# A third neighbouring pair of denominator sums added on GpSimd in a graph-attention layer

**Profile.** One profiled execution on the slowest core, in us unless ns is written; L12 is line 12 of the kernel. 1 busy time (PEld: TensorE's weight loads), 2 busy tenths in 40 slices (PEclk: granted clock), 3 DMA queues, 4 the chain that ended last, 5 costly groups with the idle time before them and its releaser, 6 DMA issues.

```text
span 4158.1 us, 60746 instructions
## 1 busy us (share of the span) xinstructions
PE 3998.4 (96%) x23172; PEld 1641.1 (39%) x23172; DVE 3172.4 (76%) x3572; ACT 2958.2 (71%) x3650; POOL 3434.6 (83%) x1737
## 2 busy tenths in 40 slices
PE   6799999999999999999999999999999999999996
PEld 3234444344444334434344434344434344333333
DVE  3577777887877877877887877887777877877873
ACT  5577777777777777777777777777777777666662
POOL 4678888888888888888888888888888888888785
PEclk9999999999999999999999999999999999999998
DMA  7643354443633445334553335543354443623300
GB/s 215 208 132 112 102 161 143 132 122 112 167 118 122 132 131 163 109 115 122 162 152 113 109 114 153 162 122 114 104 159 143 130 123 106 162 87 97 92 21 16
DMA packets 441922, 525.90 MB, mean 126 GB/s; under 512 B 22304, under 2 KB 352032, under 8 KB 441632
## 3 DMA queue, kind: packets, MB, share of 16 engines
q1 hardware_dynamic: 441632, 522.02, 42.6%
HBM read 404.50 MB, written 117.44 MB: 126 GB/s over the span
## 4 chain that ended last, share of the span: by engine, by line
PE 81%; DVE 7%; ACT 4%; issue 3%; POOL 3%; DMA 0%; DVEq 0%; SPq 0%; POOLq 0%; ACTq 0%
PE slot L800 20%; PE ctx_ps L831 19%; PE bank L862 11%; PE den_ps L814 10%; PE bank L871 9%; DVE probs L1201 4%; PE bank L767 3%; PE bank L845 3%; PE bank L747 3%; ACT slot L1107 3%; PE bank L775 2%; POOL pairs L1501 2%; DVE ctxT L1225 1%; POOL pairs L1508 1%; DVE mask L1184 1%
## 5 line engine op out<-in xcount | busy, mean ns | idle before, releaser
L1201 DVE TENSOR_TENSOR probs<-slot,mask 128x1024 f32<-128x1024 f32 x2048 | 2468.4, 1219 | 797.2 <-ACT slot L1107 722.8
L1501 POOL TENSOR_TENSOR pairs<-probs 128x1024 f32<-128x1024 f32 x1024 | 2400.8, 2365 | 554.3 <-DVE probs L1201 433.2
L1107 ACT ACTIVATE slot<-slot 128x1024 f32<-128x1024 f32 x2048 | 2060.4, 1011 | 1070.2 <-PE slot L800 1065.0
L800 PE MATMUL slot<-q_stack,k_stack 128*128 128x512 f16 x4096 | 1219.5, 382 | 62.7 <-DVE probs L1201 52.7
L831 PE MATMUL ctx_ps<-probs,v_sb 128*32 128x512 f32 x8192 | 1081.4, 600 | 0.0
L800 PEld LDWEIGHTS slot<-q_stack,k_stack 128*128 128x128 f16 x4096 | 306.1, 97 | 1171.9 <-DVE probs L1201 679.7
L862 PE MATMUL bank<-yT,w_sb 128*128 128x512 f32 x1024 | 518.3, 600 | 1.0 <-ACT yT L1056 1.0
L871 PE MATMUL bank<-w_sb,mlp 128*128 128x256 f32 x2048 | 517.6, 384 | 0.0
L814 PE MATMUL den_ps<-pairs,ones 128*32 128x512 f32 x3584 | 472.1, 605 | 3.6 <-POOL pairs L1501 3.6
L871 PEld LDWEIGHTS bank<-w_sb,mlp 128*128 128x128 f32 x2048 | 381.4, 190 | 155.2 <-issue 53.3
L831 PEld LDWEIGHTS ctx_ps<-probs,v_sb 128*32 128x32 f32 x8192 | 204.0, 109 | 520.9 <-issue 489.4
(11 more groups left out here) (105 smaller groups left out, 2335.3 us busy)
## 6 DMA issues: line engine op xcount, KB each, us to landing
adj_cols<-in_adj SPq DMA_DIRECT2D x256, 512.0 KB, 3.9
adj_rows<-in_adj SPq DMA_DIRECT2D x256, 512.0 KB, 4.5
qk_dram<-mlp SPq DMA_DIRECT2D x64, 512.0 KB, 4.2
q_stack<-qk_dram SPq DMA_DIRECT2D x256, 128.0 KB, 5.6
k_stack<-qk_dram SPq DMA_DIRECT2D x56, 512.0 KB, 7.7
yT<-in_x SPq DMA_DIRECT2D x33, 512.0 KB, 5.4
qk_dram<-mlp SPq DMA_DIRECT2D x64, 256.0 KB, 2.5
y<-h_dram SPq DMA_DIRECT2D x32, 512.0 KB, 4.6
```

The lines of the kernel that those rows point to most:

```text
L800: mm = pe.matmul(slots[half][:, e, :], k_stack[:, h, kt * P:(kt + 1) * P], q_stack[:, h, :], start=True, stop=True)
L1107: act.activation(slots[half][:], slots[half][:], ACT.Exp, scale=EXP_SCALE) \
L1201: dve.tensor_tensor(probs[:, s % PR, 2 * half:2 * half + 2, :], slots[half][:], mask[:, at:at + 1, :].to_broadcast([P, 2, T]), ALU.mult).t ...
L1501: gp.tensor_tensor(pairs[:, m % 2, heads], probs[:, a, heads], probs[:, a + 1, heads], ALU.add) \
```

**Starting point.**

- time, median of 3: 4162.71 us (4162.35 to 4163.02)
- profiled execution: its time, its span: 4159.89 us, 4158.1 us
- granted TensorE clock, mean: 0.992
- busy: TensorE matmul, VectorE, ScalarE, GpSimd: 96%, 76%, 71%, 83%
- chain that ended last: PE 81%, DVE 7%, ACT 4%, issue 3%, POOL 3%
- denominator sums on TensorE (L814): 3584 instructions, 472.1 us busy, mean 605 ns
- pair additions on GpSimd (L1501): 1024, 2400.8 us busy, mean 2365 ns

**Computes.**

```python
h = jnp.maximum(_layernorm(x, axis=-1), 0.0)            # x: (8, 2048, 256) f32, adj: (8, 2048, 2048) int32
allowed = (adj > 0) | (jnp.swapaxes(adj, 1, 2) > 0) | eye
q, k, v = heads of (h @ Wqkv.T + bqkv)                  # 8 heads of 32
scores = jnp.where(allowed[:, None], einsum('bhqd,bhkd->bhqk', q * scale, k), -jnp.inf)
attn = jax.nn.softmax(scores, axis=-1)
ctx = einsum('bhqk,bhkd->bhqd', attn, v)
h = _layernorm(h + ctx @ Wo.T + bo, ln1_g, ln1_b)
ff = jax.nn.relu(h @ W1.T + b1) @ W2.T + b2
out = x + _layernorm(h + ff, ln2_g, ln2_b)
```

**Change tried.** The group of four steps r = 4 is treated as r = 5 and 6 are: after pair 9, GpSimd adds pair 8 and pair 9, in two halves, and TensorE makes one sum at step 24 where it made two, at steps 20 and 22. In GpSimd's list quad 4 stands right behind pair 9 (place (9, 2)), ahead of what already stood there.

```diff
-QUADS = {"pool": (5, 6), "dve": ()}
+QUADS = {"pool": (4, 5, 6), "dve": ()}
...
-POOL_AT = {"z_pow": (0, 0), "diag0": (0, 0), "zg": (2, 0), "zo": (2, 0), "diag1": (2, 1), "res": (3, 0),
+POOL_AT = {"quad4": (9, 2), "quad5": (11, 2), "quad6": (13, 2), "z_pow": (0, 0), "diag0": (0, 0), "zg": (2, 0), "zo": (2, 0), "diag1": (2, 1), "res": (3, 0),
            "low_Q": (3, 1), "y_pow": (3, 1), "diag2": (4, 1), "low_K": (5, 0), "diag3": (5, 2), "diag4": (7, 1),
-           "x1a": (7, 2), "x1b": (8, 0), "x_pow": (9, 2), "diag5": (10, 0), "quad5": (11, 2), "diag6": (12, 0),
-           "quad6": (13, 2), "diag7": (14, 1), "x2": (15, 0)}
+           "x1a": (7, 2), "x1b": (8, 0), "x_pow": (9, 2), "diag5": (10, 0), "diag6": (12, 0),
+           "diag7": (14, 1), "x2": (15, 0)}
...
-              "diag1": (7, 2), "diag2": (8, 2), "diag3": (9, 1), "low_Q": (9, 2), "diag4": (11, 0),
+              "diag1": (7, 2), "diag2": (8, 2), "diag3": (9, 1), "quad4": (9, 2), "low_Q": (9, 2), "diag4": (11, 0),
```

**Estimate beforehand.** The prediction took TensorE, 81% of the chain and without a gap in steps 20 to 28, as the bound: 4162.7 - 27.5 (one sum less a unit) + 15 (waits near step 20 and at step 28) = 4150 us, range 4132 to 4170.

**Effect.** The edit hardly moved the run time (+0.42%).

| kernel | median | ratio to before, 95% interval |
|---|---|---|
| before, same chip | 4162.53 us | |
| changed | 4180.3 us (4178.65 to 4181.1) | 1.0042 [1.0029, 1.0055] |

A forecast was written before the change was run, and what follows sets the result against it.

The forecast's parts named there:

- a sum costs about 0.86 us wherever it stands: TensorE, steps 20 to 24: two sums removed, one added, so one less in each of 32 units saves 27.5 us.
- 0.12 us for VectorE near step 20: Near step 20, where VectorE is nearly the later one: 0.12 us lost in each unit, 3.8 us.
- The hold through GpSimd: Pair 11 waits for step 24's sum, delaying pair 12 for step 28: 0.1 us in 24 units, 1.1 us in eight.
- The 1.1 us of diagonal work: GpSimd before pair 12, in a quarter of the units: shows as a wait of 1.1 us in eight units, 8.8 us.
- GpSimd's added time itself: GpSimd, before pair 11: two more additions a unit, 4.7 us, 151 us in all; most fits into a 3.6 us wait.
- its slightly high terms for the added sum and for step 28: Step 24's sum costs about 0.86 us; step 28's wait for pair 12 costs 2.4 + 8.8 us over all units.
- The rival that the prediction named: VectorE's context work holds TensorE at step 20, pair 12 holds step 28 by 1.5 us: 4183 us; slower by over 0.2%: 0.15.

**Why the prediction was wrong.**

The prediction was 4150 us, 12.5 us faster; the kernel took 4180.3 us, 17.8 us slower. Below, a sum is TensorE's addition of one of GpSimd's buffers over the partitions, a pair is GpSimd's addition of the masked scores of two steps, and a quad that of two pairs; the work has 32 units of 32 steps.

**The main cause: the removed sums were priced at their time on the chain, and TensorE could not use that time.** The prediction said that a sum costs about 0.86 us wherever it stands, so that two fewer would bring TensorE to step 24 up to 1.72 us earlier, less 0.12 us for VectorE near step 20. That step failed. The traces give 0.53 us for the sum at step 20 and 0.2 us for that at step 22. With TensorE's half of the change alone (two sums out, one put in at step 24, nothing added on GpSimd, so that one pair is missing from the denominators) the scores of step 24 started 0.73 us earlier, the added sum then cost 0.84 us, and the kernel took 4174.1 us against 4162.6 us. With the sum of step 22 alone left out, and its pair with it, the time fell by 0.17% (0.9983 [0.9973, 0.9992]), and a unit by 0.20 us. So two sums worth 0.73 us together were exchanged for one that costs 0.84 us, and no gain was left on TensorE. The slowdown itself is then +0.11 us a unit from this exchange, +0.30 us from step 28, which waits for a late pair of GpSimd, and +0.14 us from an instruction of VectorE that GpSimd holds up, both told below.

The reason is the round from the scores of a step (0.6 us) through ScalarE's exponential (1.02 us) and VectorE's mask (1.24 us) to the next step's scores, with the gaps between them 3.05 us from start to start. At step 22 TensorE's own work, with the sum, filled 3.26 us; without it the step falls to 3.05 us and TensorE waits, 0.58 us in the kernel with TensorE's half alone. At step 20 VectorE is behind with the transposes and the reciprocal of the denominators, and the scores of step 21 wait for it. At step 24 TensorE's work had just filled the round (3.05 us), so that every bit of a sum put there lengthens it: 3.89 us. The chain of the kernel before named TensorE without a gap in all of these steps. This was read as "time taken off TensorE is time gained", but a chain shows the last to arrive, not how close the next one was. How close it was stood in the timeline of the kernel before. These are the masks of the first halves of steps 20, 22 and 24 (each cut out by a narrow window), and behind each the scores that need it:

```profile
2056.14 1.19 DVE L1201 TENSOR_TENSOR probs<-slot,mask 128x1024 f32<-128x1024 f32 x1
2057.92 0.60 PE L800 MATMUL slot<-q_stack,k_stack 128*128 128x512 f16 x2
...
2064.33 1.23 DVE L1201 TENSOR_TENSOR probs<-slot,mask 128x1024 f32<-128x1024 f32 x1 [2.21 <-ACT slot L1107]
2065.82 0.61 PE L800 MATMUL slot<-q_stack,k_stack 128*128 128x512 f16 x2
...
2071.38 1.23 DVE L1201 TENSOR_TENSOR probs<-slot,mask 128x1024 f32<-128x1024 f32 x1 [1.00 <-ACT slot L1107]
2072.66 0.60 PE L800 MATMUL slot<-q_stack,k_stack 128*128 128x512 f16 x2
```

The scores start 0.59, 0.27 and 0.06 us behind the end of the mask (means of units 2 to 26). Scores that do wait for a mask start 0.06 us behind it in the changed kernel, so the room was 0.53, 0.21 and 0.00 us. That is what leaving out the sums of steps 20 and 22 brought (0.53 and 0.20 us), and why the one put into step 24 was paid in full.

**The hold through GpSimd was right in mechanism and near in size.** The prediction said that pair 11 must wait for the sum of step 24, so that pair 12 ends when VectorE wants it for step 28, with 0.1 us lost in ordinary units and 1.1 us in eight units with diagonal work, 11 us in all. With TensorE's half alone a unit lost another 0.29 us against the kernel before at steps 28 and 29 (0.1 us in most units, 0.75 us in every fourth), 9 us in all. It had no added work on GpSimd, so the late sum makes this hold. The 1.1 us of diagonal work was too high: its two instructions took 0.54 us together, as in this row of the kernel before, and such a unit lost 0.75 us.

```profile
1952.68 0.54 POOL L1446 TENSOR_SCALAR_AFFINE_SELECT adj_rows<-adj_rows 128x128 int32<-128x128 int32 x2
```

**GpSimd's added time itself was rightly called nearly free, with one part left out.** 151 us of work were forecast to fit in; the busy time grew by 157 us, and work of nearly that length put behind pair 9, with TensorE's sums left as they were, left the time where it was (ratio 1.0000 [0.9991, 1.0010]). Left out was that the addition overlaps VectorE's scaling of the context, which reads two tensors in SBUF: it took 2.56 us instead of 0.67 us. In the changed kernel this costs 0.14 us a unit: with the scaling behind step 23 the kernel took 4174.3 us, and a unit was 0.41 us longer than before, not 0.55. The Trainium skill ("SBUF — State Buffer", section "SBUF: two separate sides") says that a VectorE instruction with two SBUF inputs and a GpSimd instruction that reads SBUF exclude each other for the whole instruction. The trace agrees: the scaling ended 0.5 us behind the first half of GpSimd's addition, the two halves of the addition took 5.12 us and not 4.7 us, and the masking, whose scores come from PSUM, kept its 1.2 us beside GpSimd. But it does not agree for every GpSimd instruction: beside GpSimd's power instruction on 128x4 elements, recorded for 1.01 us, the scaling of the kernel before kept its 0.67 us, in 20 units. The measurement decides there. That beside a long addition the scaling grows could be read before the change: the same scaling for the other group of heads, at step 4, already took 1.65 us in the mean.

**The sum of a unit, as the traces have it:** -0.53 (sum at step 20 gone) - 0.20 (sum at step 22 gone) + 0.84 (sum at step 24) + 0.30 (pair 12 late for step 28) + 0.14 (scaling held) = +0.55 us; 32 units make 17.6 us, 17.8 us were measured. The prediction had -1.72 + 0.12 in place of the first two, and that one step is 0.87 us a unit, 28 us of the 30 us of the miss. The scaling that it left out is another 4.5 us; its slightly high terms for the added sum and for step 28 take some 2 us back.

**The rival that the prediction named,** 4183 us by TensorE coming to step 24 no earlier and step 28 held by 1.5 us, had nearly the right time. Half of it was so: TensorE came only 0.6 us earlier, with VectorE's denominator work in its way at step 20. But step 28 was held for 0.3 us and not 1.5, a figure that no row gave, and it took 0.86 us off for a sum although TensorE was to gain nothing. Its 0.64 us a unit came near the measured 0.55 us by luck.

What settles the cause is that the same work, with the new sum at step 22 instead of step 24, took 4155.3 us against 4162.6 us of the kernel before (0.9985 [0.9976, 0.9995]): the full price at step 24 and the hold of step 28 both went with the sum's place. What stays open is how much could be had with the sum at step 22 and the scaling in a place free of GpSimd. The one other place that was tried is behind step 23: there pair 11 held the scaling (1.93 us), the mask of step 24 came late, a unit lost 0.93 us at that step, and the kernel took 4171.6 us.

**What to carry to other kernels.**

Where engines pass a small set of buffers round in each step, price a piece taken off the busiest engine step by step: in the trace of before, take the start of what comes next on that engine less the end of what it needs from another engine. Less the usual gap between the two (0.06 us here), that was all that leaving out a sum brought, and the sum put into a step without such room cost its full time. When work of several steps is merged and done later, look at which step it leaves and which it lands in, and at what now waits for the later moment. An instruction moved beside another engine's can grow three- to fourfold (0.67 to 2.56 us here), and whether that costs anything depends on the step, so look at who runs beside it in the trace of the new order and not of the old one.

**What the runs showed of the hardware.**

A VectorE multiplication of two SBUF tensors of 128x512 f32 took 0.67 us alone and up to 2.9 us when a GpSimd addition or multiplication of 128x1024 f32 in SBUF (2.1 to 2.4 us) ran beside it; GpSimd's was in turn up to 0.5 us longer. It did not grow beside GpSimd's small power instruction (128x4, 1.01 us): 0.67 us.
